# Causal masks of two softmax attention layers: the maxima's mask moved from TensorE to VectorE, the scores' masks laid first, and products with the values run two parts at once in every other step

## The chip, the cores and the metric

The kernel runs on one core of a Trainium2 chip. PE is TensorE (matmuls; PEld its weight loads), DVE is VectorE, ACT is ScalarE, POOL is GpSimd, SP issues DMAs. The metric is the device time of one execution in microseconds (us), lower is better.

## The reference

Four layers stand one after another, each x = x + attention(norm x) * silu(ffn(norm x)) for x of 8 x 512 tokens of width 128. Layers 0 and 2 are linear attention, and the change leaves them alone. Layers 1 and 3 are causal softmax attention with 16 heads of width 8, followed by a mixture of experts. Layer 1's scores are cut by a causal mask; layer 3 adds a decay that is a power of the distance:

```python
scores = jnp.einsum('bhnd,bhmd->bhnm', Q, K) / jnp.sqrt(jnp.float32(dk))
scores = scores + power_law_mask(N, DECAY_SCALE)[None, None]   # layer 3: -0.25 log(i - j), -inf for j > i
attn = jax.nn.softmax(scores, axis=-1)                         # layer 1: causal mask alone
out = jnp.einsum('bhnm,bhmd->bhnd', attn, V)
```

## The kernel before

`softmax_layer` builds layer 1 and layer 3 from the same code (`power_law` is true in layer 3). Each engine has its own instruction stream, written out by hand, and waits on counting semaphores. A layer's attention goes over the batch b = 0..7 (a hardware loop for 1..6), and in a batch over 16 steps h = 0..15, called steps 0 to 15 here. In step h PE does, in this order (`body`, L1130 on):

- `scores(b, h)`: four matmuls (L1059; 512, 384, 256 and 256 columns) give head h's scores with keys on partitions in PSUM banks 0 to 2; each bank waits for the exponentials (`probs`) of head h - 1 from the same bank. In layer 1 four matmuls of 128 columns with a bf16 identity (L1074) then add the causal mask on the diagonal blocks; in layer 3 eight matmuls add the decay table's high and low parts (L1066, L1069). Each bank's last matmul lets ACT start its exponentials (L563, three instructions a head).
- `max_scores`: the scores of head h + 5 (AHEAD) once more, with queries on partitions, for the row maxima: four matmuls (L1032) in three parts, each in one of banks 3 to 5, then four masking matmuls of 128 columns (L1037), after which DVE reduces each piece to the negated row maximum (L826, four instructions a head: 512, 384, 256 and 128 columns).
- `times_values`: one of the four parts of probabilities x values of the group of four heads that was finished last (L1091; 512, 384, 128 and 256 columns in steps with h % 4 = 0, 1, 2, 3). Each part is four 32-column tiles of the array, in fp32, so two passes: x8 in the trace.
- what the step has besides: transposes of outputs (L1101, L1109) or tokens (L1010), the output projection (L1119, step 9), values (L1016, step 13), queries and keys of a later group (L1001 to L1003; steps 1, 8, 12 and 15), and in steps 2, 6, 10 and 14 `transpose_max` (L1046): it transposes the maxima of four heads, the last of which is the head whose maxima were just asked for, and so waits for DVE.

The banks 3 to 5 go round by a table, `TURNS`: whatever takes a bank next waits (`turn`) until its last user's data have been read. ACT makes the exponentials and copies; DVE rounds queries and keys (L795), normalises outputs (L834, L838) and reduces; POOL makes the masked queries `qm`.

Of the kernel before, what the change touches and what calls it, by code (L numbers as in the profile page):

```python
# [22 lines left out]
F32 = mybir.dt.float32  # L23
# [6 lines left out]
P = 128  # L30
# [150 lines left out]
QM = 8  # L181
# [52 lines left out]
def softmax_layer(nc, layer, g, d):  # L234
# [4 lines left out]
    with ExitStack() as ctx:  # L239
# [419 lines left out]
        def _(dve):  # L659
# [157 lines left out]
            def neg_maxima(k, h, ahead):  # L817

                if h % 4 == 0:

                    dve.wait_ge(s["maxT"].sem, s["maxT"].now(k, h // 4))
                for part, pieces in enumerate(MAX_PARTS):
                    dve.wait_ge(s["max_ps"].sem, s["max_ps"].now(k, 3 * h + part + 1))
                    src = bank[turn_bank("max", ahead, h, part)]
                    for i, lo, n in pieces:
                        dve.tensor_reduce(neg_max[:, i, 96 + h:97 + h], src[:, lo:lo + n], AX.X,  # L826
                                          ALU.max, negate=True).then_inc(s["neg_max"].sem, 1)
# [112 lines left out]
        def _(pe):  # L940
# [79 lines left out]
            def max_scores(k, h, ahead, parts):  # L1020

                gr = h // 4
                pe.wait_ge(s["qm"].sem, s["qm"].now(k, h + 1))
                if h % 4 == 0:
                    pe.wait_ge(s["qk_lo"].sem, s["qk_lo"].now(k, 2 * gr + 2))
                outs = []
                for part, pieces in enumerate(MAX_PARTS):
                    out = turn(k - ahead, parts, "max", ahead, h, part)
                    outs.append(out)
                    for i, lo, n in pieces:  # L1030
                        n = max(n, 256)
                        pe.matmul(out[:, lo:lo + n], qm[0:96, h % QM, i * P:(i + 1) * P],  # L1032
                                  k4[0:96, gr, 0:n], start=lo == 0, stop=False,
                                  skip_group_check=True)
                for out, pieces in zip(outs, MAX_PARTS):
                    for i, lo, n in pieces:
                        last = pe.matmul(out[:, lo + i * P:lo + (i + 1) * P], g["ident_bf"][:, :],  # L1037
                                         g["causal_q"][:, :], start=False, stop=True,
                                         skip_group_check=True)
                    last.then_inc(s["max_ps"].sem, 1)  # L1040
# [9 lines left out]
            def scores(b, h):  # L1050
# [3 lines left out]
                blocks = [(0, 0, 0, T), (1, 1, 0, T - P), (2, 3, 0, 256), (2, 2, 256, 256)]  # L1054
                for c, kb, lo, n in blocks:
                    if kb != 2:

                        pe.wait_ge(s["probs"].sem, s["probs"].now(b, 3 * (h - 1) + c + 1))
                    pe.matmul(bank[c][:, lo:lo + n], k4[:, gr, kb * P:(kb + 1) * P],  # L1059
                              qm[:, h % QM, T - n:T], start=lo == 0, stop=False,  # L1060
                              skip_group_check=True)
                for c, kb, lo, n in blocks:
                    if power_law:
# [8 lines left out]
                    else:  # L1072
                        at = lo + (P if kb == 3 else 0)
                        last = pe.matmul(bank[c][:, at:at + P], g["ident_bf"][:, :],  # L1074
                                         g["causal_k"][:, :], start=False, stop=True,
                                         skip_group_check=True)
                    if kb != 3:
                        last.then_inc(s["s_ps"].sem, 1)
# [51 lines left out]
            def body(b, *parts):  # L1130
                prev, cur, nxt = parts
                for h in range(H):
# [5 lines left out]
                    if h < 4 and prev:  # L1138
                        times_values(b - 1, 3, h)
                    if h >= 4 and cur:  # L1140
# [961 lines left out]
def constants():  # L2102
# [10 lines left out]
    for e in range(16):  # L2113
# [3 lines left out]
        "c_causal_q": np.where(p[None, :] > p[:, None], NEG, 0).astype(np.float32),  # L2117
        "c_causal_k": np.where(p[:, None] > p[None, :], NEG, 0).astype(np.float32),
# [15 lines left out]
def load_constants(nc, ctx, dram):  # L2134
# [11 lines left out]
    g["causal_q"] = sb("causal_q", [P, P], BF16)  # L2146
    g["causal_k"] = sb("causal_k", [P, P], BF16)
# [18 lines left out]
    with ExitStack() as tmp:  # L2166
        raw = tmp.enter_context(nc.sbuf_tensor("raw_mask", [P, 2, P], F32))
# [6 lines left out]
        loads = [(g["ident"][:, :], dram["c_ident"]), (raw[:, 0, :], dram["c_causal_q"]),  # L2174
                 (raw[:, 1, :], dram["c_causal_k"]), (g["head_mask"][:, :], dram["c_head_mask"]),
# [25 lines left out]
        def _(dve):  # L2201
# [5 lines left out]
            dve.tensor_copy(g["causal_q"][:, :], raw[:, 0, :])  # L2207
            dve.tensor_copy(g["causal_k"][:, :], raw[:, 1, :])
# [83 lines left out]
```

## Time and profile before

| | |
|---|---|
| runs of the kernel before | 2645.78 us median of 3 (2644.28 to 2650.92) |
| the profiled execution | 2649.08 us, its span in the trace 2647.3 us |
| PE busy | 2162.0 us, 82% of the span |
| DVE, ACT, POOL busy | 1613.9 us (61%), 1077.6 us (41%), 1005.6 us (38%) |
| mean granted TensorE clock | 0.907 of full speed |
| L826, the maxima's reduces | 1024 instructions, 430.7 us busy |
| L1037, the maxima's masks | 1024 matmuls of 128 columns |

PE's busy times overlap, since a matmul's row runs on while the next streams: the start of one row to the start of the next is what it costs. A row of the timeline merges like instructions that follow each other ("x4"). "[1.25 <-DVE neg_max L826]" is idle time of that engine before the row, and what ended it. The attention of layer 1 lies at about 719 to 1204 us of the span, that of layer 3 at about 1851 to 2440 us.

### The profile page before, as it was taken

The page shows a single profiled execution, that of the slowest core. Times are in us where ns is not written, and L with a number is a line of the kernel's source. Part 1 is how long each engine was busy: PE and PEld are TensorE (multiplying, and loading weights), DVE is VectorE, ACT ScalarE, POOL GpSimd, SP SyncE. Part 2 cuts the span into 40 slices and gives each one's busy share as a digit, 9 for nine tenths or more (in the row PEclk, how much of TensorE's full clock was granted, in tenths as well). Part 3 has the DMA queues.
Part 4 walks back from the last instruction along what each step waited for, and adds up shares of the span by engine and source line. Part 5 has one row for each costly group of instructions (what it writes and reads, how often), then busy time and mean ns, then how long its engine had stood idle before and what let it go on. Part 6 is the DMA issues. An engine that isn't in the chain of part 4 may idle for free. (4 is left out here: it accounts for less than half of the span.)

```text
span 2647.3 us, 47074 instructions
## 1 busy us (share of the span) xinstructions
PE 2162.0 (82%) x13742; PEld 1677.8 (63%) x13743; DVE 1613.9 (61%) x3399; ACT 1077.6 (41%) x2211; POOL 1005.6 (38%) x1101
## 2 busy tenths in 40 slices
PE   3888888877689988999964787856999999999994
PEld 2556555555566666667963565645777777777994
DVE  5777877777556565564456777776545555544444
ACT  2333333333155555555542323221444444444663
POOL 3222232332245544543543343432343434342444
PEclk9999899888599999999986887775999999999997
DMA  7100000001000000001230000010000000000223
GB/s 253 58 0 0 0 0 0 0 0 44 35 10 10 11 9 9 9 12 57 74 109 14 0 0 0 0 52 34 9 10 7 9 7 8 7 9 19 64 69 124
DMA packets 43013, 75.62 MB, mean 29 GB/s; under 512 B 8950, under 2 KB 32502, under 8 KB 41974
## 3 DMA queue, kind: packets, MB, share of 16 engines
q1 hardware_dynamic: 29500, 52.71, 6.0%
q0 software_dynamic: 9216, 19.94, 2.3%
q10 hardware_dynamic: 4224, 2.10, 0.3%
q8 instruction: 33, 0.54, 0.1%
q14 instruction: 40, 0.33, 0.0%
HBM read 52.70 MB, written 35.00 MB: 33 GB/s over the span
## 5 line engine op out<-in xcount | busy, mean ns | idle before, releaser
L826 DVE TENSOR_REDUCE neg_max<-psum 128x1 f32<-128x512 f32 (+3 forms) x1024 | 430.7, 483 | 394.6 <-PE psum L1037 394.3
L563 ACT ACTIVATE probs<-psum 128x384 f32<-128x384 f32 (+1 forms) x768 | 348.7, 527 | 279.1 <-PE psum L1069 171.4
L447 POOL TENSOR_SCALAR qm<-q,head_mask 16x512 fp32r<-16x512 f32 x256 | 175.6, 697 | 546.6 <-ACT q L542 297.0
L1032 PE MATMUL psum<-k,qm 96*128 96x256 f32 (+2 forms) x1024 | 238.0, 349 | 34.0 <-DVE neg_max L826 19.8
L494 POOL DMA_INDIRECT y_rows<-probs,to_row x160 | 154.8, 968 | 194.9 <-ACT probs L632 166.9
L1059 PE MATMUL psum<-qm,k 128*128 128x256 f32 (+2 forms) x1024 | 226.3, 343 | 0.3 <-ACT probs L563 0.3
L438 POOL TENSOR_SCALAR qm<-q,head_mask 96x512 fp32r<-96x512 f32 x256 | 178.5, 701 | 104.3 <-DVE q L795 90.4
L1032 PEld LDWEIGHTS psum<-k,qm 96*128 96x128 f32 x1024 | 176.5, 195 | 62.3 <-issue 20.2
L1059 PEld LDWEIGHTS psum<-qm,k 128*128 128x128 f32 x1024 | 176.3, 191 | 49.4 <-issue 24.2
L1091 PE MATMUL psum<-probs,vs 128*32 128x512 f32 (+3 forms) x2048 | 190.3, 445 | 0.0
L1524 ACT ACTIVATE silu<-psum 128x512 f32<-128x512 f32 x136 | 81.2, 597 | 228.3 <-PE psum L165 226.6
L1207 PE MATMUL psum<-wdn,probs 128*128 x1280 | 162.5, 275 | 0.0
L163 PE MATMUL psum<-xnT_hi,wup_hi 128*128 128x512 f32 x272 | 149.9, 551 | 12.4 <-DVE hid_raw L1650 12.4
L1066 PE MATMUL psum<-decay_hi,ident_r 128*128 128x256 f32 (+2 forms) x512 | 160.0, 323 | 0.0
L1717 PE MATMUL psum<-hid,wdn 128*128 128x512 f32 x272 | 147.4, 625 | 13.9 <-DVE hid L1659 13.9
L1069 PE MATMUL psum<-decay_lo,ident_r 128*128 128x256 f32 (+2 forms) x512 | 153.9, 323 | 0.0
L1207 PEld LDWEIGHTS psum<-wdn,probs 128*128 128x128 f32 x1280 | 152.8, 192 | 0.0
L1650 DVE TENSOR_TENSOR hid_raw<-psum,silu 128x512 f32<-128x512 f32 x128 | 88.4, 691 | 86.9 <-PE psum L165 86.7
L454 POOL DMA_INDIRECT sorted<-tok,place x128 | 129.2, 1009 | 30.0 <-issue 29.1
L1294 POOL TENSOR_SCALAR u_hi<-u 128x1152 fp32r<-128x1152 f32 x64 | 81.1, 1268 | 131.4 <-DVE u L1320 121.3
L1329 POOL TENSOR_TENSOR u_lo<-u,u_hi 128x1152 fp32r<-128x1152 f32 x48 | 126.6, 2637 | 3.3
L1384 PE MATMUL psum<-u_hi,upto 128*128 128x384 f32 x192 | 78.5, 409 | 46.7 <-POOL u_lo L1329 32.3
(266 smaller groups left out, 4968.1 us busy)
## 6 DMA issues: line engine op xcount, KB each, us to landing
xs<-sorted SPq DMA_DIRECT2D x84, 144.0 KB
probs<-y_rows SPq DMA_DIRECT2D x32, 256.0 KB, 4.1
wup<-l_wup SPq DMA_DIRECT2D x2, 2048.0 KB, 7.8
wdn<-l_wdn SPq DMA_DIRECT2D x2, 2048.0 KB, 7.7
y_rows<-probs,to_row POOLq DMA_INDIRECT x160, 2.2
stage<-l_wup SPq DMA_DIRECT2D x17, 128.0 KB, 2.2
x_res<-L_attn_x ACTq DMA_DIRECT2D x8, 256.0 KB, 6.4
sorted<-tok,place POOLq DMA_INDIRECT x128, 2.3
```

The lines of the kernel that those rows point to most:

```text
L163: pe.matmul(out, w_hi, m["xnT_hi"][:, :], start=True, stop=False)
L438: pool.tensor_scalar(qm[0:96, h % QM, :], q4[0:96, gr, :].bitcast(F32), g["head_mask"][0:96, h:h + 1], 1.0, ALU.mult, ALU.mult).then_inc(s ...
L447: pool.tensor_scalar(qm[96:112, h % QM, :], q4[96:112, gr, :].bitcast(F32), g["head_mask"][96:112, h:h + 1], 1.0, ALU.mult, ALU.mult).then ...
L494: pool.indirect_dma_start(y_rows[:, :], bass.IndirectOffsetOnAxis(to_row[:, u, h:h + 1], 0), y_sb[:, u, h, :], None).then_inc(y_out[u].sem ...
L563: act.activation(probs[:, h % RH, at:at + n], bank[c][:, lo:lo + n], ACT.Exp, scale=float(HD) ** -0.5).then_inc(s["probs"].sem, 1)
L826: dve.tensor_reduce(neg_max[:, i, 96 + h:97 + h], src[:, lo:lo + n], AX.X, ALU.max, negate=True).then_inc(s["neg_max"].sem, 1)
L1032: pe.matmul(out[:, lo:lo + n], qm[0:96, h % QM, i * P:(i + 1) * P], k4[0:96, gr, 0:n], start=lo == 0, stop=False, skip_group_check=True)
L1059: pe.matmul(bank[c][:, lo:lo + n], k4[:, gr, kb * P:(kb + 1) * P], qm[:, h % QM, T - n:T], start=lo == 0, stop=False, skip_group_check=True)
L1066: pe.matmul(bank[c][:, lo:lo + n], g["ident_r"][:, :], g["decay_hi"][:, at:at + n], start=False, stop=False, skip_group_check=True)
L1069: last = pe.matmul(bank[c][:, lo:lo + n], g["ident_r"][:, :], g["decay_lo"][:, at:at + n], start=False, stop=True, skip_group_check=True)
L1091: last = pe.matmul(bank[6 + gr % 2][32 * j:32 * j + 32, q0:T], vs[:, gr % 2, kb, j, :], probs[:, (4 * gr + j) % RH, at:at + T - q0], start ...
L1207: last = pe.matmul(out, hid[u % 2][:, c, h * P:(h + 1) * P], wdn[:, bass.ds(e, 1), c * D:(c + 1) * D] .rearrange("p a c -> p (a c)"), star ...
```

## The change

Three things change in layers 1 and 3, and the constants with them.

1. The four masking matmuls of `max_scores` (L1037) go. DVE adds the mask itself: each reduce becomes a `tensor_tensor_reduce`, which adds a mask table from SBUF to the scores in PSUM, multiplies by -1, writes the result over the scores in PSUM and gives the minimum. In the built program that is two instructions, the pass over the columns and a one-column one that brings the minimum out. The wait for PE stands on a semaphore increment of its own ahead of it. The mask table is now 128 x 512 in fp32.
2. In layer 1 `scores` lays the masks first (three matmuls of 128, 128 and 256 columns, each starting its bank) and adds the scores on top; each bank's scores matmul now lets ACT start.
3. `times_values` runs in odd steps alone, two parts one right after the other: parts 0 and 1 in steps with h % 4 = 1, parts 2 and 3 in steps with h % 4 = 3.

```diff
                 for part, pieces in enumerate(MAX_PARTS):
                     dve.wait_ge(s["max_ps"].sem, s["max_ps"].now(k, 3 * h + part + 1))
+                    dve.sem_inc(passed, 1)
                     src = bank[turn_bank("max", ahead, h, part)]
                     for i, lo, n in pieces:
-                        dve.tensor_reduce(neg_max[:, i, 96 + h:97 + h], src[:, lo:lo + n], AX.X,
-                                          ALU.max, negate=True).then_inc(s["neg_max"].sem, 1)
+                        dve.tensor_tensor_reduce(src[:, lo:lo + n], src[:, lo:lo + n],
+                                                 g["causal_q"][:, T - n:T], -1.0, 3e38, ALU.add,
+                                                 ALU.min, neg_max[:, i, 96 + h:97 + h])\
+                            .then_inc(s["neg_max"].sem, 1)
...
-                outs = []
                 for part, pieces in enumerate(MAX_PARTS):
                     out = turn(k - ahead, parts, "max", ahead, h, part)
-                    outs.append(out)
                     for i, lo, n in pieces:
                         n = max(n, 256)
-                        pe.matmul(out[:, lo:lo + n], qm[0:96, h % QM, i * P:(i + 1) * P],
-                                  k4[0:96, gr, 0:n], start=lo == 0, stop=False,
-                                  skip_group_check=True)
-                for out, pieces in zip(outs, MAX_PARTS):
-                    for i, lo, n in pieces:
-                        last = pe.matmul(out[:, lo + i * P:lo + (i + 1) * P], g["ident_bf"][:, :],
-                                         g["causal_q"][:, :], start=False, stop=True,
+                        last = pe.matmul(out[:, lo:lo + n], qm[0:96, h % QM, i * P:(i + 1) * P],
+                                         k4[0:96, gr, 0:n], start=lo == 0, stop=True,
                                          skip_group_check=True)
                     last.then_inc(s["max_ps"].sem, 1)
...
+                if not power_law:
+
+                    for c, at, n in ((0, 0, P), (1, 0, P), (2, P, 2 * P)):
+                        pe.wait_ge(s["probs"].sem, s["probs"].now(b, 3 * (h - 1) + c + 1))
+                        pe.matmul(bank[c][:, at:at + n], g["ident_bf"][:, :],
+                                  g["causal_k"][:, 0:n], start=True, stop=False,
+                                  skip_group_check=True)
...
+                    last = pe.matmul(bank[c][:, lo:lo + n], k4[:, gr, kb * P:(kb + 1) * P],
+                                     qm[:, h % QM, T - n:T], start=power_law and lo == 0,
+                                     stop=not power_law, skip_group_check=True)
+                    if not power_law and kb != 3:
+                        last.then_inc(s["s_ps"].sem, 1)
...
-                    if h < 4 and prev:
+                    if h in (1, 3) and prev:
+                        times_values(b - 1, 3, h - 1)
                         times_values(b - 1, 3, h)
-                    if h >= 4 and cur:
+                    if h > 4 and h % 2 and cur:
+                        times_values(b, h // 4 - 1, h % 4 - 1)
                         times_values(b, h // 4 - 1, h % 4)
```

Where the instructions stand, first on PE, in step 2 of layer 1's first batch: the scores, the maxima of head 7, and the transposes of the maxima (`qm` are masked queries, `k_1` the keys). Before:

```order
811 L1059 MATMUL psum<-qm,k_1 128x512
812 L1059 MATMUL psum<-qm,k_1 128x384
813 L1059 MATMUL psum<-qm,k_1 128x256 x2
814 L1074 MATMUL psum<-causal_k,ident_bf 128x128 x4
815 L1032 MATMUL psum<-k_1,qm 128x512
816 L1032 MATMUL psum<-k_1,qm 128x384
817 L1032 MATMUL psum<-k_1,qm 128x256 x2
818 L1037 MATMUL psum<-causal_q,ident_bf 128x128 x4
819 L1091 MATMUL psum<-probs,vs 32x128 x4
820 L1046 MATMUL psum<-ident,neg_max 112x128 x4
```

The same step on PE in the changed kernel (L1055 the scores' masks, L1061 the scores, L1033 the maxima's scores, L1042 the transposes):

```order
822 L1055 MATMUL psum<-causal_k,ident_bf 128x128 x2
823 L1055 MATMUL psum<-causal_k,ident_bf 128x256
824 L1061 MATMUL psum<-qm,k_1 128x512
825 L1061 MATMUL psum<-qm,k_1 128x384
826 L1061 MATMUL psum<-qm,k_1 128x256 x2
827 L1033 MATMUL psum<-k_1,qm 128x512
828 L1033 MATMUL psum<-k_1,qm 128x384
829 L1033 MATMUL psum<-k_1,qm 128x256 x2
830 L1042 MATMUL psum<-ident,neg_max 112x128 x4
```

The scores' masks have moved ahead of the scores; between the maxima's last matmul and the transposes that wait for DVE there is nothing any more, where four masks and a part of the values' product stood. That part now stands in step 3, with the next one (the end of step 3 on PE, changed kernel):

```order
836 L1033 MATMUL psum<-k_1,qm 128x512
837 L1033 MATMUL psum<-k_1,qm 128x384
838 L1033 MATMUL psum<-k_1,qm 128x256 x2
839 L1090 MATMUL psum<-probs,vs 32x128 x4
840 L1090 MATMUL psum<-probs,vs 32x256 x4
```

On DVE one head's maxima were four reduces:

```order
296 L823 REGISTER_ALU
297 L826 TENSOR_REDUCE neg_max<-psum 128x1
298 L823 REGISTER_ALU
299 L826 TENSOR_REDUCE neg_max<-psum 128x1
300 L823 REGISTER_ALU
301 L826 TENSOR_REDUCE neg_max<-psum 128x1 x2
```

and are four pairs in the changed kernel, the second of each pair with one column to write and none to read:

```order
412 L823 REGISTER_ALU
413 L827 ISA psum,neg_max<-psum,causal_q 128x512
414 L827 ISA neg_max 128x1
415 L823 REGISTER_ALU
416 L827 ISA psum,neg_max<-psum,causal_q 128x384
417 L827 ISA neg_max 128x1
418 L823 REGISTER_ALU
419 L827 ISA psum,neg_max<-psum,causal_q 128x256
420 L827 ISA neg_max 128x1
421 L827 ISA psum,neg_max<-psum,causal_q 128x128
422 L827 ISA neg_max 128x1
```

## Rows read from the trace of the kernel before

**Rows 1.** Windows of one batch each, layer 1 and layer 3, with their columns.
```profile
core 0: us, PE busy (x) PEld busy (x) DVE busy (x) ACT busy (x) POOL busy (x), PEclk, DMA share, GB/s
842.00:904.00 62.00, 55.64 (x464) 40.13 (x464) 37.44 (x88) 32.74 (x68) 30.42 (x41) 1.00 0.03 10
2080.00:2156.00 76.00, 70.94 (x531) 55.97 (x530) 38.38 (x88) 33.16 (x67) 30.79 (x42) 1.00 0.02 8
```

**Rows 2.** Groups by line and shape: busy us, mean ns; idle before, releaser.
```profile
L1046 PE MATMUL psum<-ident,neg_max 128*112 128x128 f32 x256 | 42.4, 290 | 82.7 <-DVE neg_max L826 82.7
```

**Rows 3.** Timeline of PE, step 6 of a batch, layer 1: start us, us, what.
```profile
927.33 0.88 PE L1059 MATMUL psum<-qm,k 128*128 128x512 f32 x4
...
928.25 0.90 PE L1032 MATMUL psum<-k,qm 96*128 96x512 f32 x4
929.00 0.40 PE L1037 MATMUL psum<-causal_q,ident_bf 128*128 128x128 bf16 x4
929.33 0.42 PE L1091 MATMUL psum<-probs,vs 128*32 128x128 f32 x8
931.00 0.65 PE L1046 MATMUL psum<-ident,neg_max 128*112 128x128 f32 x4 [1.25 <-DVE neg_max L826]
931.41 0.88 PE L1059 MATMUL psum<-qm,k 128*128 128x512 f32 x4
```

**Rows 4.** Timeline of DVE in the same step.
```profile
929.26 1.68 DVE L826 TENSOR_REDUCE neg_max<-psum 128x1 f32<-128x512 f32 x4 [0.67 <-PE psum L1037]
```

**Rows 5.** Timeline of PE, the end of layer 3's step 10 and its start.
```profile
2121.59 0.88 PE L1059 MATMUL psum<-qm,k 128*128 128x512 f32 x4
...
2123.59 0.81 PE L1032 MATMUL psum<-k,qm 96*128 96x512 f32 x4
...
2126.66 0.89 PE L1059 MATMUL psum<-qm,k 128*128 128x512 f32 x4
```

**Rows 6.** Groups by line and shape: masks, largest reduces, and an addition from PSUM.
```profile
L1037 PE MATMUL psum<-causal_q,ident_bf 128*128 128x128 bf16 x1024 | 104.7, 226 | 0.0
...
L826 DVE TENSOR_REDUCE neg_max<-psum 128x1 f32<-128x512 f32 x256 | 176.9, 691 | 394.6 <-PE psum L1037 394.3
...
L1650 DVE TENSOR_TENSOR hid_raw<-psum,silu 128x512 f32<-128x512 f32 x128 | 88.4, 691 | 86.9 <-PE psum L165 86.7
```

**Rows 7.** Timeline of DVE in the experts: two instructions of two columns each.
```profile
1251.35 0.25 DVE L908 COPY c_row<-xs 128x2 f32 x1
1251.42 0.19 DVE L910 CAST to_row<-xs 128x2 int32 x1
```

**Rows 8.** Timeline of PE, steps 8 and 11 of a batch, layer 1, around the values' products.
```profile
936.38 1.06 PE L1091 MATMUL psum<-probs,vs 128*32 128x512 f32 x8
937.38 0.50 PE L1001 MATMUL psum<-xnT_hi,wqk_hi 128*128 128x512 f32 x1
937.72 0.40 PE L1002 MATMUL psum<-xnT_hi,wqk_lo 128*128 128x512 f32 x1
...
949.52 0.64 PE L1091 MATMUL psum<-probs,vs 128*32 128x256 f32 x8
950.09 0.91 PE L1059 MATMUL psum<-qm,k 128*128 128x512 f32 x4
```

**Rows 9.** Timeline of ACT: the exponentials of step 6, layer 1.
```profile
928.32 1.36 ACT L563 ACTIVATE probs<-psum 128x512 f32<-128x512 f32 x3 [1.65 <-PE psum L1074]
```

**Rows 10.** Timeline of PE: step 3 of a batch and of the next but one.
```profile
854.14 0.88 PE L1059 MATMUL psum<-qm,k 128*128 128x512 f32 x4
...
856.70 0.92 PE L1059 MATMUL psum<-qm,k 128*128 128x512 f32 x4
...
916.46 1.23 PE L1059 MATMUL psum<-qm,k 128*128 128x512 f32 x4
...
920.55 0.90 PE L1059 MATMUL psum<-qm,k 128*128 128x512 f32 x4
```

**Rows 11.** Windows of two stretches of layer 1, columns as in rows 1.
```profile
916.80:920.20 3.40, 3.40 (x20) 2.73 (x22) 0.61 (x1) 1.95 (x4) 2.35 (x4) 0.50 0.00 0
1104.50:1107.90 3.40, 3.40 (x15) 3.11 (x16) 0.00 (x0) 1.60 (x4) 1.37 (x2) 0.50 0.00 0
```

**Rows 12.** The page, part 2: GB/s that the DMA engines moved, 40 slices.
```profile
GB/s 253 58 0 0 0 0 0 0 0 44 35 10 10 11 9 9 9 12 57 74 109 14 0 0 0 0 52 34 9 10 7 9 7 8 7 9 19 64 69 124
```

More of the change, by code:

```diff
@@ L1054, in scores @@
                 blocks = [(0, 0, 0, T), (1, 1, 0, T - P), (2, 3, 0, 256), (2, 2, 256, 256)]
+                if not power_law:
[4 more added lines that the diff above has]
+                                  skip_group_check=True)
                 for c, kb, lo, n in blocks:
-                    if kb != 2:
+                    if power_law and kb != 2:
                         pe.wait_ge(s["probs"].sem, s["probs"].now(b, 3 * (h - 1) + c + 1))
[L1059 to L1063, printed above, removed]
+                    last = pe.matmul(bank[c][:, lo:lo + n], k4[:, gr, kb * P:(kb + 1) * P],
[3 more added lines that the diff above has]
+                        last.then_inc(s["s_ps"].sem, 1)
+                if power_law:
+                    for c, kb, lo, n in blocks:
                         at = 0 if kb == 3 else P
@@ L1071, in scores @@
                                          skip_group_check=True)
[L1072 to L1078, printed above, removed]
+                        if kb != 3:
+                            last.then_inc(s["s_ps"].sem, 1)
             def times_values(k, gr, n):
@@ L2116, in constants @@
         "c_ident": np.eye(P, dtype=np.float32),
-        "c_causal_q": np.where(p[None, :] > p[:, None], NEG, 0).astype(np.float32),
-        "c_causal_k": np.where(p[:, None] > p[None, :], NEG, 0).astype(np.float32),
+        "c_causal_q": np.where(np.arange(T)[None, :] - (T - P) > p[:, None], NEG,
+                               0).astype(np.float32),
+        "c_causal_k": np.tile(np.where(p[:, None] > p[None, :], NEG, 0), (1, 2)).astype(np.float32),
         "c_head_mask": head,
@@ L2145, in load_constants @@
     g["ident_bf"] = sb("ident_bf", [P, P], BF16)
-    g["causal_q"] = sb("causal_q", [P, P], BF16)
-    g["causal_k"] = sb("causal_k", [P, P], BF16)
+    g["causal_q"] = sb("causal_q", [P, T], F32)
+    g["causal_k"] = sb("causal_k", [P, 2 * P], BF16)
     g["head_mask"] = sb("head_mask", [P, H], F32)
@@ L2166, in load_constants @@
     with ExitStack() as tmp:
-        raw = tmp.enter_context(nc.sbuf_tensor("raw_mask", [P, 2, P], F32))
+        raw = tmp.enter_context(nc.sbuf_tensor("raw_mask", [P, 2 * P], F32))
         raw_tri = tmp.enter_context(nc.sbuf_tensor("raw_tri", [P, P], F32))
@@ L2173, in load_constants @@
         block = tmp.enter_context(nc.Block())
-        loads = [(g["ident"][:, :], dram["c_ident"]), (raw[:, 0, :], dram["c_causal_q"]),
-                 (raw[:, 1, :], dram["c_causal_k"]), (g["head_mask"][:, :], dram["c_head_mask"]),
+        loads = [(g["ident"][:, :], dram["c_ident"]), (g["causal_q"][:, :], dram["c_causal_q"]),
+                 (raw[:, :], dram["c_causal_k"]), (g["head_mask"][:, :], dram["c_head_mask"]),
                  (raw_dec[:, :], dram["c_decay"]), (raw_tri[:, :], dram["c_tri"]),
@@ L2206, in _ @@
             dve.tensor_scalar(g["after"][:, :], raw_tri[:, :], -1.0, 1.0, ALU.mult, ALU.add)
-            dve.tensor_copy(g["causal_q"][:, :], raw[:, 0, :])
-            dve.tensor_copy(g["causal_k"][:, :], raw[:, 1, :])
+            dve.tensor_copy(g["causal_k"][:, :], raw[:, :])
             dve.tensor_copy(g["decay_hi"][:, :], raw_dec[:, :]).then_inc(narrowed, 1)
```

## Prediction

> **What bounds the kernel now.** I read the windows of one batch first, to see which engine fills the two attentions; then the groups by line, to see where PE stands idle and who ends it; then the timeline of PE and DVE through single steps, since what the change is worth is read from one step's chain. PE is busy 55.64 of 62.00 us in layer 1's batch (90%) and 70.94 of 76.00 in layer 3's (93%), while DVE has 37 to 38 and ACT about 33 [rows 1]. So columns taken off PE shorten the span, as long as nothing that PE waits for grows. The one wait of weight is `transpose_max` in steps 2, 6, 10 and 14: 82.7 us of idle time before L1046, all ended by DVE's maxima [rows 2]. Each transposes group is four of the 256 instructions, so there are 64 such waits, 1.29 us each. I call these four steps T steps. The timeline of step 6 shows one, 1.25 us long [rows 3], and layer 3's step 10 has the same tail: 3.07 us from its maxima to the next step [rows 5], against 3.16 in layer 1 [rows 3].
>
> So a batch has 4 steps whose end is set by DVE's chain and 12 set by PE's columns. The change has a different answer in each, and I sum them apart.
>
> **The masks of the maxima off PE.** Four masks take 0.40 us as a merged row [rows 3] and 0.226 alone [rows 6], so each moves the next by (0.40 − 0.226) / 3 = 0.058, and a step loses 4 x 0.058 = 0.23 us. The scores' masks in layer 1 keep their columns (128 + 128 + 256 against 4 x 128): nothing on PE.
>
> **Two parts in one go.** A part costs its columns and a switch. The 512-column part moves the next matmul by 1.00, the 256-column part by 0.57 [rows 8]: 0.43 for 256 columns, so 0.14 are left at zero columns. Ahead of a part, the masks' 0.23 ends at 929.23 and the part starts at 929.33 [rows 3]: another 0.10. A switch in and out is thus 0.24, and a pair of steps saves one. A 128-column part streams for about 0.43 / 2 = 0.22.
>
> **T steps.** Let m be the start of the maxima's matmuls. Before: masks at m + 0.75, DVE at 929.26 = m + 1.01, 1.68 us of reduces to m + 2.69, transposes at m + 2.75, next step 0.41 later [rows 3, 4]. After, the first matmul of 512 columns alone lets DVE start. Such a row lasts 0.40 to 0.50 [rows 8], and DVE stood 0.03 behind its first mask's end (929.26 against 929.00 + 0.226), so DVE starts at m + 0.43 to m + 0.53; I take m + 0.55, with a little for the increment in front: 0.46 earlier. The pass itself should cost the same: the 512-column reduce has 691 ns, and an addition of two inputs, one in PSUM, also 691 [rows 6]. But it is followed by the second instruction of each pair, four per head, all on this chain. No row shows one. The nearest is a two-column instruction of DVE: a whole row is 0.19, and with the one ahead it starts 0.07 after it [rows 7]. Below, it may cost nothing, inside the overlap that lets four reduces finish in 1.68. Above, a whole row and what it breaks of the overlap, say 0.19 + 0.08 = 0.27. I take 0.07, as these starts are the only ones shown of very small instructions in a row. A T step then changes by −0.46 + 4 x 0.07, about −0.17 (bounds −0.46 and +0.62). Neither the masks' 0.23 nor the moved 128-column part counts there, since PE waits anyway; its wait grows from 1.25 to about 2.57 − 0.75 = 1.8. The part lands in the next odd step, which has lost 0.23 of masks and gains 0.22: nothing.
>
> The Trainium skill, page "VectorE: DVE Perf Modes", section "The DRAIN you can't avoid", says that a DVE instruction does not start until the pipe is empty and that the count of instructions is what to keep low. By it each read would cost its whole row, the second rival's price; starts 0.07 apart [rows 7] speak against that here.
>
> No DVE row of these groups writes PSUM, and the new pass writes over the scores there. Between nothing and a second pass (1.68 per T step, 64 x 1.68 = 108 us) I take nothing; the far end I hold for under one in twenty, and it lies outside the range.
>
> **Pairs without a T step.** The even step loses masks and its part with the switch, the odd step takes the part: 2 x 0.23 + 0.24 = 0.70 less work. But steps 4, 8 and 12 go on, right after the maxima, with transposes or queries and keys that take one of the banks 3 to 5, which DVE must have read. The part used to stand in between (1.00 us in step 8 [rows 8]). Now PE is there at m + 0.75, while the first maximum is done at m + 0.55 + 0.69 + 0.07 = m + 1.31, with 0.05 for the signal m + 1.36: a new wait of 0.61. These three pairs gain 0.09 each. Pair (0, 1) takes no bank behind the maxima: −0.70. In layer 1 the exponentials limit it: they start 1 us after the step (928.32 to 927.33) and take 1.36 [rows 9, 3]; with the masks first (0.23) and one row of 512 columns (up to 0.50 [rows 8]) they can start 0.72 to 0.73 after it, and end at 2.08. PE is through step 0 at 0.92 + 0.75 = 1.67 [rows 3] and comes to the last bank's mask two masks later, 1.79; so some 0.3 goes back. I count 0.35 of the 0.70 as gained. In layer 3 the scores section alone takes 2.00 (2121.59 to 2123.59 [rows 5]), which hides ACT.
>
> **Sum.** Layer 1's batch: 4 x −0.17 − 3 x 0.09 − 0.35 = −1.30, x8 = −10.4. Layer 3's: −0.68 − 0.27 − 0.70 = −1.65, x8 = −13.2. Constants: the mask table in fp32 adds some 256 KB, at the 253 GB/s of the first slice [rows 12] +1.0. Together −22.6.
>
> **The clock.** Twice in layer 1 the granted clock fell to 0.50 for 3.4 us [rows 11], which is 1.2 in place of 2.4 GHz, each time in the step that follows a step 2's wait; step 3 then took 4.09 instead of 2.56 us [rows 10], +1.5. The T step's wait grows by almost a half, and nothing stands any more between maxima and transposes. In layer 1, 2 of the 8 step-2 waits brought a dip; I take that share for all 32 of its T steps, that is 8, so 6 more: +9. Layer 3's decay matmuls keep its steps fuller, and none there. The sum is −13.6: 2649.08 − 13.6 = 2635.5 for an execution like the profiled one. The runs' median lies 3.3 below that, so 2632.
>
> The Trainium skill, page "TensorE: Matmul & The Clock Gate", section "Part 1: The HAM clock gate", says that the throttled state is the default and that activity releases it. By that rule a longer idle stretch in every T step speaks against this change; its price is the first rival below.
>
> **Rivals.**
> 1. The clock. If half of the 64 T waits bring a dip, 32 x 1.5 = +48: −22.6 + 48 = +25, time 2671. It decides from 22.6 / 1.5 = 15 dips on. For it: two dips of exactly this kind are there. Against it: 30 waits of the same sort in layer 1 have none.
> 2. The reads are dear. At 0.19 each, a T step changes by −0.46 + 0.76 = +0.30 and the three bank waits grow by 0.12. Against the sum, 64 x 4 x 0.12 + 48 x 0.12 = 37 more: +23, time 2669. It turns slower from 0.07 + 13.6 / 304 = 0.115 a read on (304 reads on the path). For it: a pair writes the same one-column tile as the reduce did, as an instruction more. Against: the starts in rows 7.
> 3. The reads are free and no dip comes: −22.6 − 304 x 0.07 = −44, time 2602. For it: four reduces' rows overlap already.
> 4. The pairs give nothing: bank waits and exponentials take all of the 0.70, in both layers. Then the T steps alone, 64 x −0.17 = −11, +1 and +9: −1, time 2645. For it: PE's new idle time behind the maxima, which nothing covers.
> That the change doesn't do what it says is out: the order of instructions shows masks gone from PE, pairs on DVE and parts together.
>
> **How the numbers follow.** Forecast case 0.40, clock 0.17, dear reads 0.13, free reads 0.12, no gain 0.18. A measurement of this kernel tells about 0.3% (8 us) from no change. Faster: 0.40 + 0.12 = 0.52. Same: 0.18. Slower: 0.17 + 0.13 = 0.30. The range goes from a little under the free reads, 2598, to 2685, which takes in both slow rivals and some 14 us of their joining; beyond lie both slow rivals in full together and a second pass.
>
> **What would show it.** In DVE's timeline, the start of the second instruction behind its pass (0.07 right, 0.19 or more the second rival, none the third) and the pass at 0.69 for 512 columns; DVE's start at m + 0.55. In PE's groups, idle time before the transposes of about 64 x 1.8 = 115 us. Step 6 at about 3.9 us in layer 1 (4.08 now [rows 3]), step 10 at 4.9 in layer 3 (5.07 [rows 5]). A new wait of about 0.6 us on DVE behind the maxima in steps 4, 8 and 12, and one on ACT in step 1 of layer 1 alone. The granted clock at 0.50 in some 8 places of layer 1; none in layer 3. The forecast is wrong if the pair costs more than 0.11 over the reduce, if dips come in tens, or if the parts in a row still cost a switch each.

## The result, and the profile after

| | before | changed |
|---|---|---|
| median of the runs | 2648.35 us (2644.28 to 2656.43, 4 runs) | 2717.29 us (2700.93 to 2723.34, 4 runs) |
| ratio | | 1.025, 95% interval 1.0206 to 1.0295 |
| profiled execution, its span | 2649.08, 2647.3 us | 2700.93, 2699.0 us |
| layer 1's attention, first scores to last | 485.2 us | 491.4 us |
| layer 3's attention | 589.2 us | 641.8 us |

The change is slower, and the time lies outside the forecast's range. Nearly all of it came in layer 3 (+52.6 us), the rest of the growth in layer 1 (+6.2); the parts around the attentions are 7 us shorter. Three views tell why: windows over each attention whole (columns as in rows 1), the groups by line, and the timelines.

Windows of layer 1's and layer 3's attention, first in the kernel before, then in the changed one, and last one stretch of the changed layer 1 at the low clock:

```profile
718.80:1204.00 485.20, 434.42 (x3572) 314.04 (x3570) 288.34 (x665) 256.15 (x521) 236.71 (x316) 0.99 0.03 10
1850.80:2440.00 589.20, 548.37 (x4080) 433.29 (x4078) 289.78 (x665) 257.26 (x522) 238.04 (x316) 1.00 0.03 9
...
713.87:1205.29 491.42, 408.22 (x2946) 293.16 (x2945) 313.28 (x1156) 252.70 (x522) 240.02 (x317) 0.95 0.03 11
1846.75:2488.55 641.80, 560.34 (x3580) 445.42 (x3578) 315.03 (x1157) 261.73 (x522) 237.91 (x317) 0.92 0.03 9
...
1001.74:1005.12 3.38, 3.38 (x15) 3.12 (x15) 0.12 (x1) 1.95 (x4) 1.37 (x2) 0.52 0.00 0
```

The reader is to look at the granted clock, the third column from the end. Over the two attentions it was 0.99 and 1.00 before. Now it is 0.95 and 0.92: stretches of 3.4 us at 0.50, as in rows 11 (1.2 in place of 2.4 GHz), fill about 2 x 0.05 x 491 = 49 us of layer 1 and 2 x 0.08 x 642 = 103 us of layer 3. That is the time spent at the low clock, not the time lost by it. The clock record of the trace has 13 of these stretches in layer 1 and 31 in layer 3, against 2 and 0 before.

Timeline of PE in the changed kernel, step 6 of a batch in layer 1 (the step of rows 3), at the full clock:

```profile
982.33 0.38 PE L1055 MATMUL psum<-causal_k,ident_bf 128*128 128x128 bf16 x3
982.47 0.89 PE L1061 MATMUL psum<-qm,k 128*128 128x512 f32 x4
983.20 0.81 PE L1033 MATMUL psum<-k,qm 96*128 96x512 f32 x4
985.75 0.65 PE L1042 MATMUL psum<-ident,neg_max 128*112 128x128 f32 x4 [1.74 <-DVE neg_max L827]
986.24 0.38 PE L1055 MATMUL psum<-causal_k,ident_bf 128*128 128x128 bf16 x3
```

The step takes 986.24 − 982.33 = 3.91 us, less than the 4.08 before. DVE in the same step, to set beside rows 4:

```profile
983.79 0.70 DVE L827 CUSTOM_DVE_ANT_0 psum<-psum,causal_q 128x512 f32<-128x512 f32 x1 [0.68 <-PE psum L1033]
984.41 0.14 DVE L827 DVE_READ_ACCUMULATOR2_ANT neg_max<- 128x1 f32 x1
984.41 0.60 DVE L827 CUSTOM_DVE_ANT_0 psum<-psum,causal_q 128x384 f32<-128x384 f32 x1
...
985.56 0.14 DVE L827 DVE_READ_ACCUMULATOR2_ANT neg_max<- 128x1 f32 x1
```

From the first pass to the end of the last read DVE needs 985.70 − 983.79 = 1.91 us, against 1.68. A read has a row of 0.14 us, but the next pass starts with it (984.41 twice), so a pair costs (1.91 − 1.68) / 4 = 0.06 more than a reduce.

Groups by line and shape, the waits on DVE's maxima (in this order: queries and keys; the transposes, to set beside rows 2; tokens):

```profile
L1004 PE MATMUL psum<-xnT_hi,wqk_hi 128*128 128x512 f32 x128 | 61.4, 480 | 17.4 <-DVE neg_max L827 17.4
...
L1042 PE MATMUL psum<-ident,neg_max 128*112 128x128 f32 x256 | 46.8, 312 | 113.5 <-DVE neg_max L827 113.5
...
L1013 PE MATMUL psum<-ident,xn_b 128*128 128x128 f32 x64 | 11.3, 304 | 9.2 <-DVE neg_max L827 9.2
```

Last, a place where DVE waits for nothing that a semaphore shows. Its timeline about the end of a turn of layer 3's loop (the branch back is issued at 2084.10), and PE's beside it:

```profile
2083.39 0.75 DVE L795 SCALAR_TENSOR_TENSOR q<-psum,bqk,q 32x512 fp32r<-32x512 f32 x1 [0.83 <-ACT q L534]
2084.17 0.74 DVE L795 SCALAR_TENSOR_TENSOR k<-psum,bqk,k 32x512 fp32r<-32x512 f32 x1
2089.66 0.70 DVE L827 CUSTOM_DVE_ANT_0 psum<-psum,causal_q 128x512 f32<-128x512 f32 x1 [4.75 <-issue]
```

```profile
2085.02 0.82 PE L1033 MATMUL psum<-k,qm 96*128 96x512 f32 x4
...
2090.52 1.96 PE L1033 MATMUL psum<-k,qm 96*128 96x512 f32 x4 [2.75 <-DVE neg_max L827]
```

PE had started the maxima's matmuls at 2085.02 and DVE began 4.64 us later. "issue" means that DVE waited for nothing that the profile shows. Ahead of the maxima's passes (L827), all idle time of this kind is in five places:

```profile
  issue: 23.0, 5
```

They are the five branches back of layer 3's loop. Packets of a queue that brings instructions start at 2085.1 and 2087.8, inside the gap, and at 2090.4, right behind it. The page of the profile, part 3, has 40 such packets on that queue before and 70 now:

```profile
q14 instruction: 40, 0.33, 0.0%
...
q14 instruction: 70, 0.57, 0.1%
```

33 of them come during layer 3's loop, against 6 before. So my theory A: the change without these two things does about what was forecast, and the two outweigh it: the clock, and code that DVE loads anew at the end of every turn. The rivals: that the new instruction pair itself is dear, and that the longer waits, not the clock, are the loss.

### The profile page after: what moved, and what is told of

The parts are those of the page before. It is cut to its first block and busy times, and to the rows that moved or that the text cites. A ratio compares the mean times of both kernels' runs of the same rounds, so it can differ in the third digit from the quotient of the medians.

```text
span 2699.0 us, 46545 instructions
## 1 busy us (share of the span) xinstructions
PE 2140.0 (79%) x12590; PEld 1664.3 (62%) x12591; DVE 1664.6 (62%) x4422; ACT 1078.7 (40%) x2211; POOL 1008.0 (37%) x1101
## 5 line engine op out<-in xcount | busy, mean ns | idle before, releaser
L827 DVE CUSTOM_DVE_ANT_0 psum<-psum,causal_q 128x512 f32<-128x512 f32 (+3 forms) x1024 | 474.2, 521 | 349.7 <-PE psum L1033 325.2
L1033 PE MATMUL psum<-k,qm 96*128 96x256 f32 (+2 forms) x1024 | 243.9, 354 | 52.0 <-DVE neg_max L827 36.7
L1061 PE MATMUL psum<-qm,k 128*128 128x256 f32 (+2 forms) x1024 | 242.6, 362 | 0.0
L1033 PEld LDWEIGHTS psum<-k,qm 96*128 96x128 f32 x1024 | 185.4, 204 | 90.8 <-issue 22.9
L1061 PEld LDWEIGHTS psum<-qm,k 128*128 128x128 f32 x1024 | 186.4, 204 | 23.8 <-issue 5.6
L1070 PE MATMUL psum<-decay_hi,ident_r 128*128 128x256 f32 (+2 forms) x512 | 174.7, 350 | 0.0
L1090 PE MATMUL psum<-probs,vs 128*32 128x512 f32 (+3 forms) x2048 | 173.6, 459 | 0.0
L1073 PE MATMUL psum<-decay_lo,ident_r 128*128 128x256 f32 (+2 forms) x512 | 169.3, 350 | 0.0
L1718 PE MATMUL psum<-hid,wdn 128*128 128x512 f32 x272 | 147.0, 623 | 11.3 <-DVE hid L1660 11.3
L827 DVE DVE_READ_ACCUMULATOR2_ANT neg_max<- 128x1 f32 x1024 | 141.4, 138 | 1.1
L1042 PE MATMUL psum<-ident,neg_max 128*112 128x128 f32 x256 | 46.8, 312 | 113.5 <-DVE neg_max L827 113.5
```

The costliest lines, as they stand in the source:

```text
L827: dve.tensor_tensor_reduce(src[:, lo:lo + n], src[:, lo:lo + n], g["causal_q"][:, T - n:T], -1.0, 3e38, ALU.add, ALU.min, neg_max[:, i, 96 ...
L1033: last = pe.matmul(out[:, lo:lo + n], qm[0:96, h % QM, i * P:(i + 1) * P], k4[0:96, gr, 0:n], start=lo == 0, stop=True, skip_group_check=True)
L1061: last = pe.matmul(bank[c][:, lo:lo + n], k4[:, gr, kb * P:(kb + 1) * P], qm[:, h % QM, T - n:T], start=power_law and lo == 0, stop=not po ...
L1070: pe.matmul(bank[c][:, lo:lo + n], g["ident_r"][:, :], g["decay_hi"][:, at:at + n], start=False, stop=False, skip_group_check=True)
L1090: last = pe.matmul(bank[6 + gr % 2][32 * j:32 * j + 32, q0:T], vs[:, gr % 2, kb, j, :], probs[:, (4 * gr + j) % RH, at:at + T - q0], start ...
```

## The experiments

All ratios are to the kernel before on the same chip (its medians lie at 2648.5 to 2649.1 us). "Dips" are stretches of 3.4 us at 0.50 in the two attentions, from the clock record of the one profiled execution. They were 2 before and are 44 in the changed kernel, 10 of which lie in steps 1 and 2 of layer 3, right behind the five gaps. A "load" is code that DVE loads anew behind a branch. Step lengths go from the first scores of a step to the first scores of the next.

**The loop's place in the code.** 40 increments of a counter that nothing reads, ahead of layer 3's DVE program:

```diff
+            if power_law:
+                for _ in range(40):
+                    dve.sem_inc(passed, 1)
             choose()
```

> The changed kernel with 40 semaphore increments more on DVE at the start of layer 3's program, ahead of its loop: the loop's instructions are the same and only lie elsewhere in the code. Theory A (the loss has two parts: code of DVE's loop in layer 3 is loaded anew behind each branch back, 5 times some 6 us; and the clock falls to 0.50 some 29 times more than before, each +1.5 us): what is loaded depends on where the loop lies, so the gap behind the branch goes from 5.2 to about 0.3 us, step 1 of layer 3's batches 2 to 6 from 12.4 to about 6.2, and the time falls by 25 to 32 us, to a ratio of about 1.013. Theory B (the custom instruction or the writing over PSUM is what is slow behind a branch or anywhere): gap and time stay, ratio 1.025.

Measured: 2665.80 us, ratio 1.0085 (1.0052 to 1.0118). DVE's timeline at the same branch, and the page's packets:

```profile
2080.91 0.74 DVE L798 SCALAR_TENSOR_TENSOR k<-psum,bqk,k 32x512 fp32r<-32x512 f32 x1
2082.35 0.70 DVE L830 CUSTOM_DVE_ANT_0 psum<-psum,causal_q 128x512 f32<-128x512 f32 x1 [0.70 <-PE psum L1036]
```

```profile
q14 instruction: 46, 0.38, 0.0%
```

The gap is gone, DVE waits for PE again, and 7 packets come during the loop. Step 1 of layer 3's batches 2 to 6 took 11.3 to 12.6 us and now takes 6.22: 30 us over the five, 6.0 each, as the theory has it. In the profiled executions the attentions shrink by 37 us in all (1133.2 to 1096.1). Layer 3 has 8 dips fewer besides the 10 behind the gaps. Layer 1, which the shift leaves as it was, has 18 in place of 13 and is 7.7 us longer, so a count of dips in one execution can move by five with nothing changed. 31 are left. The median fell by 51 us, more than the 25 to 32 I expected.

The second form of it, 128 increments in place of 40:

> The changed kernel with 128 increments more on DVE ahead of layer 3's loop in place of the 40 of shift_loop. Instructions come in packets of 8192 bytes in the trace, some 2 to 3 of them for one turn of 282 instructions, so I take 128 instructions a packet as an estimate. Theory A (what counts is where the loop lies against these packets): a shift by a whole packet changes nothing, the gap behind the branch stays at about 5 us and some 33 packets of instructions come during layer 3's loop, as in the changed kernel. Theory B (any shift, or the added time before the loop, removes it): gap 0.3 to 1.4 us and some 7 packets, as in shift_loop.

One execution: 2696.91 us, 5.1 to 5.3 us from each branch to the increment ahead of DVE's next pass (5.2 to 5.4 in the changed kernel), 33 packets in the loop, 44 dips.

```profile
q14 instruction: 71, 0.58, 0.1%
```

So neither the kind of instruction nor the mere presence of added increments decides, and what is left is where the loop of 282 instructions lies in the code. That the place counts against packets of 8192 bytes, taken as 128 instructions (an estimate), fits both shifts; two shifts alone do not prove the period.

**The clock.** In the four waiting steps PE is given work that it throws away (on top of shift_loop):

```diff
             def transpose_max(k, gr, ahead, parts):
                 out = turn(k - ahead, parts, "maxT", ahead, gr, 0)
+                for _ in range(8):
+                    pe.matmul(out[:, 0:2 * P], g["ident_bf"][:, :], g["causal_k"][:, :],
+                              start=True, stop=True, skip_group_check=True)
```

> The changed kernel with the 40 increments that moved layer 3's loop (as in shift_loop, 2666 us), and in the four steps that wait for DVE eight bf16 matmuls of 256 columns more, ahead of the transposes of the maxima; they write the bank that these transposes overwrite, so they add work and no result. Theory A (what is left of the loss is the clock, which falls because PE stands idle there): the filler, some 0.9 us in a wait of 1.8, lies wholly inside the wait for DVE; dips in the two attentions go from 31 to under 8, and the time falls by 1.3 to 1.6 us a dip, 30 to 40 us, although PE does more: ratio 0.993 to 0.999. Theory B (the waits themselves are the loss): the filler brings nothing or costs its own time, ratio 1.008 or above.

Measured: 2614.89 us, ratio 0.9876 (0.9846 to 0.9905). Windows of both attentions, first of shift_loop, then with the filler, and PE in step 6 with the filler (L1044):

```profile
711.90:1211.00 499.10, 415.67 (x2946) 299.57 (x2945) 313.32 (x1157) 252.70 (x522) 239.62 (x316) 0.94 0.03 11
1853.80:2450.80 597.00, 529.09 (x3580) 426.97 (x3578) 316.01 (x1157) 259.71 (x521) 238.20 (x317) 0.96 0.03 9
...
709.70:1182.90 473.20, 422.41 (x3195) 298.60 (x3192) 313.22 (x1157) 252.63 (x523) 240.24 (x318) 1.00 0.03 11
1825.60:2402.30 576.70, 541.84 (x3828) 430.75 (x3826) 320.93 (x1157) 256.90 (x522) 238.76 (x319) 1.00 0.03 9
```

```profile
911.95 0.81 PE L1036 MATMUL psum<-k,qm 96*128 96x512 f32 x4
913.36 1.05 PE L1044 MATMUL psum<-causal_k,ident_bf 128*128 128x256 bf16 x8 [0.60 <-DVE neg_max L830]
914.50 0.65 PE L1048 MATMUL psum<-ident,neg_max 128*112 128x128 f32 x4
```

No dip is left. The transposes start 914.50 − 911.95 = 2.55 us behind the maxima, as without the filler (985.75 − 983.20), so DVE's chain is as long as ever. PE's idle time in it is cut up, though: 0.60 us stand ahead of the filler, where 1.74 us stood in one piece. The attentions went from 499.1 + 597.0 (shift_loop) to 473.2 + 576.7: 46 us for 31 dips, 1.5 a dip. That the low clock is this part of the loss is shown, since work was added, the transposes come no earlier and the time fell. What the forecast cites from the Trainium skill, page "TensorE: Matmul & The Clock Gate", section "Part 1: The HAM clock gate" (activity releases the throttle), agrees with these two windows at 1.00.

**DVE's mask alone** (part 1 of the change, with the parts of the values' product and the scores' masks as before; the edit goes from the changed kernel, and the scores' masks are put back where `...` stands):

```diff
...
-                    if h in (1, 3) and prev:
-                        times_values(b - 1, 3, h - 1)
+                    if h < 4 and prev:
                         times_values(b - 1, 3, h)
-                    if h > 4 and h % 2 and cur:
-                        times_values(b, h // 4 - 1, h % 4 - 1)
+                    if h >= 4 and cur:
                         times_values(b, h // 4 - 1, h % 4)
```

> The kernel before with the first part of the change alone: DVE adds the maxima's mask; the scores' masks stand behind the scores as before and each step has its one part of the values' product. Theory A: 12 steps lose up to 0.23 us and 4 steps about 0.15, 16 batches: -45 to -55; the code loads in layer 3 are there (+30); the 128-column part still covers a third of a us in the steps that wait, so dips come in fewer places than in the changed kernel (10 to 15, +15 to +22). Ratio about 0.995 to 1.005. If the dips are as many as in the changed kernel (some 35), the missing cover is not what brings them: ratio 1.01 or more.

Measured: 2617.78 us, ratio 0.9880 (0.9846 to 0.9913), below what I expected. There are 7 dips, not 10 to 15; five of them lie in layer 1 behind the waits of its step 2, with the 128-column part still in place there. The code loads are there (DVE's gaps in layer 3 are 5.2 to 5.4 us), but step 1 takes 7.8 to 9.5 us with a load and 5.46 without one, not 12 and 6.22. The 512-column part that stands in step 0 behind the maxima gives PE 1 us of other work while DVE stands, and step 0 is a longer one (3.67 against 2.58); I take that to be why. So a load costs 2.3 to 4.0 us here against 6.0 in the changed kernel, and what I added for it (+30) was its price without cover.

**The pairs of parts alone** (part 3):

```diff
-                    if h < 4 and prev:
+                    if h in (1, 3) and prev:
+                        times_values(b - 1, 3, h - 1)
                         times_values(b - 1, 3, h)
-                    if h >= 4 and cur:
+                    if h > 4 and h % 2 and cur:
+                        times_values(b, h // 4 - 1, h % 4 - 1)
                         times_values(b, h // 4 - 1, h % 4)
```

> The kernel before with the third part of the change alone: products with the values in odd steps, two parts together; masks of maxima and scores as before. Theory A: no code loads behind DVE's branch (170 instructions a turn as before). The waits before the transposes grow by 0.33, steps 4, 8 and 12 get a wait of 0.7 for a bank: 4 x 0.22 + 3 x 0.5 - 0.24 = +2.1 a batch, 16 batches +34; dips as in the changed kernel in the steps that wait, some 20 to 30, +30 to +45. Ratio 1.02 to 1.03. Rival: the switches saved outweigh it, ratio below 1.

Measured: 2685.54 us, ratio 1.0137 (1.0116 to 1.0158). The attentions grew by 21.1 and 15.8 us, 37 together, close to the +34 expected of the longer steps. The dips did not come: 4. Groups by line and shape, the transposes:

```profile
L1046 PE MATMUL psum<-ident,neg_max 128*112 128x128 f32 x256 | 42.5, 290 | 104.1 <-DVE neg_max L826 104.1
```

These waits are 104.1 / 64 = 1.63 us each, against 1.29 before and 113.5 / 64 = 1.77 in the changed kernel, and four masks still run ahead of them. So a wait longer by a quarter did not bring the clock down here; it fell in tens where masks and part were both gone. How much is due to what stands ahead of the wait, and how much to the last 0.14 us of its length, these runs do not settle, as the filler too cuts PE's idle time short. Step 2 of layer 1 suggests that the length is not all of it: PE stands idle 1.61 us there in this run and 1.62 with DVE's mask alone, where the 128-column part and no masks run ahead, and 1 of the 8 steps brought a dip here, 5 of 8 there. My expectation of 20 to 30 dips was wrong.

**The scores' masks first, alone** (part 2, in layer 1; the scores' matmuls then add to these banks):

```diff
+                    for c, at, n in ((0, 0, P), (1, 0, P), (2, P, 2 * P)):
+                        pe.wait_ge(s["probs"].sem, s["probs"].now(b, 3 * (h - 1) + c + 1))
+                        pe.matmul(bank[c][:, at:at + n], g["ident_bf"][:, :],
+                                  g["causal_k"][:, 0:n], start=True, stop=False,
+                                  skip_group_check=True)
...
```

> The kernel before with the second part of the change alone: in layer 1 the scores' masks laid first, three matmuls in place of four. PE's columns are the same; ACT gets the first bank 0.25 us earlier. In the kernel before PE waits for exponentials only 0.3 us in all, so nothing hangs on it: ratio 0.998 to 1.001. If layer 1's exponentials were what bounds some steps, up to 16 x 0.25 a batch, 32 us less: 0.988.

Measured: 2641.80 us, ratio 0.9973 (0.9958 to 0.9989). Layer 1's attention went from 485.2 to 478.6 us, so this part gains some 7 us where I had expected nothing. What in the step gains it was not tried.

**All but the pairs** (parts 1 and 2, from the changed kernel):

```diff
-                    if h in (1, 3) and prev:
-                        times_values(b - 1, 3, h - 1)
+                    if h < 4 and prev:
                         times_values(b - 1, 3, h)
-                    if h > 4 and h % 2 and cur:
-                        times_values(b, h // 4 - 1, h % 4 - 1)
+                    if h >= 4 and cur:
                         times_values(b, h // 4 - 1, h % 4)
```

> The changed kernel with the third part undone: each step has its one part of the values' product again; DVE's mask and the scores' masks laid first stay. Theory A (the loss needs the third part: without the 128-column part behind the maxima the clock falls, and without the 512-column part in step 0 a code load behind DVE's branch is bare): as DVE's mask alone (0.988) with the scores' masks first (0.997), ratio 0.982 to 0.990, under 12 dips in the attentions, five code loads in layer 3 that cost 1 to 3 us each. Theory B (DVE's mask with the scores' masks first is enough for the loss): ratio above 1.0, 20 dips or more.

Measured: 2605.47 us, ratio 0.9842 (0.9825 to 0.9858), 4 dips, step 1 of layer 3 at 7.8 to 8.2 us with the code loads. Alone, the three parts bring −1.2%, −0.3% and +1.4%, together about nothing; in one kernel they bring +2.5%. Without the third it is −1.6%. So the third part costs 4% in the company of the others: it takes away what stood between maxima and transposes, and what covered a load.

**Pairs in the even steps.** If that is the cause, the pair belongs in the step that waits (from the changed kernel):

```diff
-                    if h in (1, 3) and prev:
-                        times_values(b - 1, 3, h - 1)
+                    if h in (0, 2) and prev:
                         times_values(b - 1, 3, h)
+                        times_values(b - 1, 3, h + 1)
-                    if h > 4 and h % 2 and cur:
-                        times_values(b, h // 4 - 1, h % 4 - 1)
+                    if h >= 4 and h % 2 == 0 and cur:
                         times_values(b, h // 4 - 1, h % 4)
+                        times_values(b, h // 4 - 1, h % 4 + 1)
```

> The changed kernel with the two parts of the values' product in the even step of each pair instead of the odd one (parts 0 and 1 in steps with h % 4 = 0, parts 2 and 3 in steps with h % 4 = 2), so that they stand behind the maxima where PE waits for DVE. Theory A: the wait before the maxima's transposes falls from 1.8 to about 0.9 us, the 0.6 us waits in steps 4, 8 and 12 go, dips of the clock in the attentions fall from some 35 to under 10; 4 x 0.67 + 3 x 0.6 less per batch and 16 batches give some -70, the dips -40; the five code loads in layer 3 (+30) stay. Time about 2580 to 2610, ratio 0.975 to 0.985. Theory B: DVE's chain and its pair of instructions cost in every step wherever the parts stand; ratio above 1.01.

Measured: 2581.92 us, ratio 0.9756 (0.9733 to 0.9779), 3 dips. Then with the loop moved as well:

> Two parts in even steps, as in even_pairs, with the 40 increments more on DVE that moved layer 3's loop. Theory A: the five code loads in layer 3 go, but there the 512- and 384-column parts stand behind the maxima in steps 0 and 4, and step 1 of layer 3's batches is only 1.0 to 1.5 us longer for the load than it need be (against 6.1 in the changed kernel): 5 to 10 us less than even_pairs, 2572 to 2577, ratio 0.970 to 0.974. If each load costs its whole 5.2 us whatever covers it, 26 less: ratio 0.966.

Measured: 2572.57 us, ratio 0.9717 (0.9687 to 0.9748), the fastest of all, 76 us under the kernel before. PE's timeline in step 6, and the group of transposes:

```profile
911.51 1.15 PE L1036 MATMUL psum<-k,qm 96*128 96x512 f32 x4
912.60 0.86 PE L1093 MATMUL psum<-probs,vs 128*32 128x128 f32 x16
914.47 0.65 PE L1045 MATMUL psum<-ident,neg_max 128*112 128x128 f32 x4 [1.02 <-DVE neg_max L830]
```

```profile
L1045 PE MATMUL psum<-ident,neg_max 128*112 128x128 f32 x256 | 42.0, 288 | 65.7 <-DVE neg_max L830 65.7
```

The 128- and 256-column parts run inside the wait, which is 65.7 / 64 = 1.03 us now. Step 1 of layer 3 is 6.26 us with the loads (even_pairs) and 4.95 without: 1.3 us a load, where it was 6.0.

**Pairs in the even steps, and nothing else** (the kernel before with the last diff):

> The kernel before with two parts of the values' product in every even step, and nothing else: PE still masks the maxima, DVE has its 170 instructions a turn. Theory A: the T steps' part of 256 columns moves from the odd step behind them into the wait for DVE (0.57 + 0.10 less in each odd step behind, 4 a batch), the other pairs save a switch (0.24), no new wait for a bank: -2.7 - 0.9 = -3.6 a batch, 16 batches: -58, no dips more: ratio 0.976 to 0.981, that is nearly all that even_pairs gained, since there the mask's -50 is partly hidden by the same wait and by the code loads. Theory B: the gain of even_pairs comes from the masks off PE, and the place of the parts only keeps it: ratio 0.99 to 1.0 here.

Measured: 2629.32 us, ratio 0.9927 (0.9901 to 0.9953), no dips. I had expected −58 and got about −20. Steps 3, 7 and 11 of layer 1 shortened by 0.5 to 0.7 us as they should, but its pairs (4, 5), (8, 9) and (12, 13) became longer (9.74 against 9.07 in steps 12 and 13) and not 0.24 shorter. Part of it is a new wait for a bank ahead of the output projection (0.17 us in step 9, where the 384-column part stood before). The rest was not pursued. Set beside the other runs, the gains nearly add up: the even pairs alone bring 20 us, parts 1 and 2 without pairs 43 (no_pairs), and both together 67 (even_pairs). So the even pairs give some 20 us with the masks on PE or off it, and the larger share of the 67 comes from parts 1 and 2, which the odd pairs had turned into a loss.

## Why the prediction was wrong

**Near, and in part by luck: the sum without the clock.** The filler's run shows the change at the full clock and without loads. Its attentions are 473.2 + 576.7 = 1049.9 us against 485.2 + 589.2 = 1074.4, so −24.5, or −21.5 with before's two dips taken off. The forecast summed −10.4 − 13.2 = −23.6. What was read rightly, term by term:

- T steps: in step 6 of layer 1 DVE starts at m + 0.59 (forecast m + 0.55), the transposes at m + 2.55 (m + 2.57), and the step takes 3.91 (about 3.9); layer 3's step 10 takes 4.97 (4.9 from 5.07). The wait is 113.5 us in all (115).
- The read: 0.06 a pair (0.07). The second rival fell with it, though a read's row is 0.14 by itself. The Trainium skill, page "VectorE: DVE Perf Modes", section "The DRAIN you can't avoid", says that the next DVE operation does not start until the pipe is empty, but also that one which is not held (made to wait for the earlier ones) starts earlier. The forecast took up the first half alone; here the next pass starts with the read (984.41 twice), as in the second.
- Writing over PSUM costs nothing that shows: 0.70 us a pass of 512 columns, against 0.69 [rows 6].
- Pairs: steps 0 and 1 change by −0.39 in layer 1 and −0.81 in layer 3 (−0.35 and −0.70). The new wait for a bank is 17.4 / 30 = 0.6 us for queries and keys (0.61).

What was not: the other steps (medians of batches 1 to 6, the filler's run less before) miss in ways that cancel. The three pairs with the bank wait were to gain 0.09 each. In layer 1 they changed by +0.25, −0.05 and +0.09, in layer 3 by +0.11, +0.05 and +0.05: over 16 batches +4 us, where −4 was forecast. The T steps together gave −5 and not −11, since layer 3's lose 0.10 to 0.11 each and step 2 of layer 1 grew by 0.20. And the odd steps behind the T steps, forecast at nothing, lost 7 us. That the total came so near is in part luck.

**Wrong in size: the clock.** The step that failed is "I take that share for all 32 of its T steps, that is 8 … Layer 3's decay matmuls keep its steps fuller, and none there". Behind DVE's gaps aside, there were 13 dips in layer 1 and 21 in layer 3. At 1.5 us they make 34 x 1.5 = 51 us, where the forecast had 8 x 1.5 = 12, two of them there already. The mechanism was the one named, and from 15 dips on it was to decide. The share was read from steps that still had four masks and a part between the maxima and the wait; the change took these away and made the wait longer. The runs show that filling the wait removes the dips (none with eight filler matmuls, while the transposes come no earlier), and that a longer wait with the masks still ahead brings few (4, with waits of 1.63 us). How much of the rise is due to the missing work and how much to the longer idle time stays open. That layer 3 would be spared rested on nothing but its fuller steps, and 21 dips came there.

**Missing: the code of DVE's loop.** No term, no rival and no bound spoke of it. The count of DVE's instructions was in sight, since the order showed eight rows where four stood for each head: a turn of the loop goes from 170 to 282. In the trace of before nothing showed that this could cost, as DVE's instructions go on within 0.3 us of the branch back. It cost 5 x 6.0 = 30 us, dips behind it included. The Trainium skill, page "Runtime: NRT & Kernel Launch", section "Instruction fetch mechanics", says that a taken branch to code which the engine no longer holds forces a fetch before execution goes on. The gap of 4.75 us with two packets inside it and a third right behind agrees; a loop longer by two thirds should have made me weigh it.

The two make the result. The −24.5 already counts before's two dips as gone, so all 34 are added: −24.5 + 51 + 30 = +57 in the attentions (the windows show 58.8). With the 7 us by which the rest became shorter that is +50 in the span, which grew by 51.7. The other executions of the changed kernel, up to 2723 us, are longer than the profiled one, at mean clocks of 0.876 to 0.882 against 0.887, so they seem to have had more dips.

## What to carry to other kernels

Work taken off TensorE ahead of a wait saves nothing in that step, and it may cost the clock of the step behind it; move other work into such a wait before taking work out of it, and read the granted clock of the stretch afterwards. A sum that comes out right should still be held against its terms, as errors in them can cancel. When an edit adds instructions to an engine's hardware loop, count a turn's instructions, and look in the new trace for idle time ended by "issue" behind the branch and for packets of instructions in every turn. Parts of a change that are tried together can lose what each gains: here −1.2%, −0.3% and +1.4% became +2.5%, and the same parts with the pair one step earlier −2.4% (−2.8% with the loop moved as well).

## What was not expected of the hardware

- Adding 8 matmuls of 256 columns in 64 places made the kernel 51 us faster (2665.80 to 2614.89).
- The same loop of 282 DVE instructions runs through its branch without a gap in layer 1 and with one of 5 us in layer 3; 40 instructions ahead of it take the gap away, 128 leave it (one execution).
- What a gap of 5 us on DVE costs depends on PE's work beside it: 6.0 us a turn with PE's two parts behind the wait, 1.3 us with them ahead of it.
